# Layer norm: variance plus epsilon, power and shift in a row on GpSimd

**Profile.** One profiled execution on the slowest core, in us unless ns is written; L12 is line 12 of the kernel. 1 busy time (PEld: TensorE's weight loads), 2 busy tenths in 40 slices (PEclk: granted clock), 3 DMA queues, 4 the chain that ended last, 5 costly groups with the idle time before them and its releaser, 6 DMA issues.

```text
span 1107.1 us, 18196 instructions
## 1 busy us (share of the span) xinstructions
PE 986.6 (89%) x5894; PEld 861.1 (78%) x5894; DVE 805.6 (73%) x1785; ACT 414.1 (37%) x1025; POOL 451.7 (41%) x633
## 2 busy tenths in 40 slices
PE   5899958999993889999998999999899999999876
PEld 4677736777773788888887888888788898888755
DVE  5767886656659867777775877777677777777676
ACT  5133354333324333333332333334233433333553
POOL 6965163111106643433433333433343343475452
PEclk9999969999996999999999999999999999999898
DMA  9410101111103001011011011011010010011002
GB/s 349 152 64 36 58 1 58 58 58 57 67 1 144 11 1 58 1 39 59 1 40 60 1 39 58 1 38 59 2 39 18 41 39 1 30 55 33 1 1 76
DMA packets 12046, 52.71 MB, mean 48 GB/s; under 512 B 1712, under 2 KB 2096, under 8 KB 8880
## 3 DMA queue, kind: packets, MB, share of 16 engines
q1 hardware_dynamic: 11952, 51.47, 13.0%
HBM read 49.37 MB, written 2.10 MB: 46 GB/s over the span
## 4 chain that ended last, share of the span: by engine, by line
PE 67%; DVE 18%; issue 8%; POOL 4%; ACT 2%; DMA 0%; DVEq 0%; ACTq 0%; SPq 0%; POOLq 0%
PE bank L1172 16%; PE bank L1174 16%; PE bank L1173 15%; PE bank L1277 5%; PE bank L1278 5%; DVE q_by_sin L1026 3%; PE bank L1440 2%; PE bank L1400 2%; PE bank L1283 2%; PE bank L1284 2%; DVE pT_lo L1030 2%; DVE q_by_cos L1021 2%; DVE stats L796 2%; DVE stats L811 1%; DVE xn_lo L832 1%
## 5 line engine op out<-in xcount | busy, mean ns | idle before, releaser
L598 POOL TENSOR_SCALAR probs<-probs,row_inv 128x128 f32<-128x128 f32 (+1 forms) x256 | 104.9, 433 | 140.0 <-DVE row_inv L1145 140.0
L557 POOL TENSOR_TENSOR qT<-q_by_cos,q_by_sin 128x512 f32<-128x512 f32 x64 | 82.5, 1290 | 194.8 <-DVE q_by_sin L1026 194.8
L736 ACT ACTIVATE probs<-probs,neg_max 128x128 f32<-128x128 f32 (+1 forms) x256 | 113.6, 445 | 97.5 <-DVE neg_max L1055 97.5
L1021 DVE TENSOR_TENSOR q_by_cos<-bank,cos_sin_T 128x512 f32<-128x512 f32 x64 | 44.2, 691 | 108.7 <-PE bank L1174 107.2
L1400 PE MATMUL bank<-ident,probs 128*128 128x128 f32 x384 | 60.8, 284 | 34.8 <-DVE pT_lo L1030 27.1
L1026 DVE TENSOR_TENSOR q_by_sin<-bank,cos_sin_T 64x512 f32<-64x512 f32 x128 | 88.2, 689 | 4.0
L722 ACT ACTIVATE pT_hi<-bank 128x512 fp32r<-128x512 f32 x96 | 57.2, 597 | 71.2 <-PE bank L1400 71.2
L1172 PE MATMUL bank<-xn_hi,qkv_odd_hi 128*128 128x256 f32 x256 | 74.7, 292 | 5.9 <-issue 5.9
L1047 DVE CUSTOM_DVE_ANT_0 probs<-bank,masks 128x128 f32<-128x128 f32 (+1 forms) x256 | 78.0, 351 | 1.5 <-PE bank L1440 0.5
L728 ACT ACTIVATE oT_hi<-bank 128x512 fp32r<-128x512 f32 x64 | 37.6, 588 | 109.7 <-PE bank L1174 109.6
L1400 PEld LDWEIGHTS bank<-ident,probs 128*128 128x128 f32 x384 | 44.4, 144 | 43.0 <-DVE pT_lo L1030 34.6
(11 more groups left out here) (182 smaller groups left out, 3308.5 us busy)
## 6 DMA issues: line engine op xcount, KB each, us to landing
f_raw<-f_w SPq DMA_DIRECT2D x14, 768.0 KB, 4.4
wo_raw<-a_wo SPq DMA_DIRECT2D x8, 1024.0 KB, 4.8
qkv_even_raw<-l_qkv SPq DMA_DIRECT2D x4, 1536.0 KB, 7.5
qkv_odd_raw<-l_qkv SPq DMA_DIRECT2D x4, 1536.0 KB, 6.7
lwo_even_raw<-l_wo SPq DMA_DIRECT2D x4, 1024.0 KB, 4.8
lwo_odd_raw<-l_wo SPq DMA_DIRECT2D x4, 1024.0 KB, 4.8
a_raw<-a_w SPq DMA_DIRECT2D x8, 320.0 KB, 3.1
x<-x_in SPq DMA_DIRECT2D x8, 256.0 KB, 4.5
```

Of the source, the lines that this page charges most:

```text
L557: nc.gpsimd.tensor_tensor(qT[:, b % 2, :, 2 * j:2 * j + 2, :].rearrange("p t h c -> p h t c"), q_by_cos[:].rearrange("p (h t c) -> p h t c ...
L598: nc.gpsimd.tensor_scalar(probs[:, c], probs[:, c], row_inv[:, j:j + 1], 1.0, ALU.mult, ALU.mult).then_inc(probs_set, 1)
L736: nc.scalar.activation(probs[:, c], probs[:, c], ACT.Exp, bias=neg_max[:, j:j + 1], scale=SCALE, accum_out=row_sum[:, j:j + 1]).then_inc(e ...
L1021: nc.vector.tensor_tensor(by_cos, q, cos_sin_T[:, 0, None, :].to_broadcast([P, G // 2, 2 * P]), ALU.mult).then_inc(q_cos, 1)
```

**Old kernel.**

- median of 3 runs: 1110.93 us (1108.82 to 1111.33)
- span of the profiled execution: 1107.1 us
- TensorE matmul busy: 986.6 us (89%)
- TensorE weight load busy: 861.1 us (78%)
- VectorE busy: 805.6 us (73%)
- GpSimd busy: 451.7 us (41%)
- ScalarE busy: 414.1 us (37%)
- chain that ended last, by engine: PE 67%, DVE 18%, issue 8%, POOL 4%, ACT 2%
- mean granted TensorE clock: 0.970 of full speed

**Task.**

```python
def _layernorm(x, axis=-1, eps=1e-05):
    m = jnp.mean(x, axis=axis, keepdims=True)
    v = jnp.var(x, axis=axis, keepdims=True)
    return (x - m) / jnp.sqrt(v + eps)
```

**Patch.** The additions of epsilon and the shifts go from VectorE to GpSimd. There `minus_mean` and `var_eps` are made from the aggregated statistics, then the power, then the shift, in a row; VectorE's part of a norm ends with the aggregation, and it no longer waits for `rstd`. The shift was one instruction on VectorE (a product of three); it is two on GpSimd. The semaphore `ln_var` now counts two for each pair of tiles.

```diff
+        minus_mean = sb(ctx, "minus_mean", [P, 2, TILES])
...
-                        pool.wait_ge(ln_var, (k - 1) * CHUNKS + s + 1)
+                        pool.wait_ge(ln_mean, (k - 1) * TILES + 2 * s + 2)
+                        nc.gpsimd.tensor_scalar(minus_mean[:, 0, two], mean_var[:, two, 0], -1.0, 1.0,
+                                                ALU.mult, ALU.mult).then_inc(ln_var, 1)
+                        nc.gpsimd.tensor_scalar(var_eps[:, 0, two], mean_var[:, two, 1], LN_EPS, 1.0,
+                                                ALU.add, ALU.mult).then_inc(ln_var, 1)
+                        pool.wait_ge(ln_var, 2 * ((k - 1) * CHUNKS + s + 1))
                         nc.gpsimd.tensor_tensor(rstd[:, 0, two], var_eps[:, 0, two], minus_half[:], ALU.pow)\
                             .then_inc(ln_rstd, 1)
+                        pool.wait_ge(ln_rstd, (k - 1) * CHUNKS + s + 1)
+                        nc.gpsimd.tensor_tensor(shift[:, 0, two], minus_mean[:, 0, two], rstd[:, 0, two], ALU.mult)\
+                            .then_inc(ln_shift, 1)
...
-                        dve.wait_ge(ln_mean, (k - 1) * TILES + 2 * s + 2)
-                        nc.vector.tensor_scalar(var_eps[:, 0, 2 * s:2 * s + 2], mean_var[:, 2 * s:2 * s + 2, 1],
-                                                LN_EPS, None, ALU.add).then_inc(ln_var, 1)
...
-                def output_shift():
-                    if k and s < CHUNKS:
-                        dve.wait_ge(ln_rstd, (k - 1) * CHUNKS + s + 1)
-                        two = slice(2 * s, 2 * s + 2)
-                        nc.vector.scalar_tensor_tensor(out=shift[:, 0, two], in0=mean_var[:, two, 0], scalar=-1.0,
-                                                       in1=rstd[:, 0, two], op0=ALU.mult, op1=ALU.mult)\
-                            .then_inc(ln_shift, 1)
...
                 if k:
                     statistics()
                     new_statistics()
-                    output_shift()
                     low_parts(s)
-                    new_shift()
                 else:
                     new_statistics()
                     low_parts(s - 1)
-                    new_shift()
```

More of the change, by code:

```diff
@@ L418, in new_power @@
                         two = slice(2 * s - 2, 2 * s)
-                        pool.wait_ge(ln2_var, k * CHUNKS + s)
+                        pool.wait_ge(ln2_mean, k * TILES + 2 * s)
+                        nc.gpsimd.tensor_scalar(minus_mean[:, 1, two], mean_var2[:, two, 0], -1.0, 1.0,
+                                                ALU.mult, ALU.mult).then_inc(ln2_var, 1)
+                        nc.gpsimd.tensor_scalar(var_eps[:, 1, two], mean_var2[:, two, 1], LN_EPS, 1.0,
+                                                ALU.add, ALU.mult).then_inc(ln2_var, 1)
+                        pool.wait_ge(ln2_var, 2 * (k * CHUNKS + s))
                         nc.gpsimd.tensor_tensor(rstd[:, 1, two], var_eps[:, 1, two], minus_half[:], ALU.pow)\
                             .then_inc(ln2_rstd, 1)
+                        pool.wait_ge(ln2_rstd, k * CHUNKS + s)
+                        nc.gpsimd.tensor_tensor(shift[:, 1, two], minus_mean[:, 1, two], rstd[:, 1, two], ALU.mult)\
+                            .then_inc(ln2_shift, 1)
                 output_power()
@@ L814, in new_statistics @@
                             nc.vector.bn_aggr(mean_var2[:, t, :], stats2[:, t, :]).then_inc(ln2_mean, 1)
-                        dve.wait_ge(ln2_mean, k * TILES + 2 * s)
-                        nc.vector.tensor_scalar(var_eps[:, 1, 2 * s - 2:2 * s], mean_var2[:, 2 * s - 2:2 * s, 1],
-                                                LN_EPS, None, ALU.add).then_inc(ln2_var, 1)
-                def output_shift():
-                    if k and s < CHUNKS:
-                        dve.wait_ge(ln_rstd, (k - 1) * CHUNKS + s + 1)
-                        two = slice(2 * s, 2 * s + 2)
-                        nc.vector.scalar_tensor_tensor(out=shift[:, 0, two], in0=mean_var[:, two, 0], scalar=-1.0,
-                                                       in1=rstd[:, 0, two], op0=ALU.mult, op1=ALU.mult)\
-                            .then_inc(ln_shift, 1)
                 def low_parts(s):
@@ L833, in low_parts @@
                                                     xn_hi[:, :, c].bitcast(F32), ALU.subtract).then_inc(xn_lo_set, 1)
[L835 to L841, removed]
                 if k:
```

**After the run.** About level: a run takes 0.31% less time than it did.

| | before | after |
|---|---|---|
| median of 20 runs each | 1110.62 us | 1105.99 us |
| lowest to highest | 1106.27 to 1112.89 | 1103.57 to 1111.05 |
| ratio after to before, 95% interval | | 0.9969 (0.9957 to 0.9981) |
| span of the profiled execution | 1107.1 us | 1107.8 us |
| VectorE busy | 805.6 us | 786.1 us |

The kernel is 0.31% faster by the ratio, some 3.4 us (2.1 to 4.8); the means of the runs are 1110.13 and 1106.72 us, and the medians lie 4.6 us apart, within that interval. The profiled execution of after is one of its slower ones (it was timed at 1109.57 us), so the two spans say nothing; stretches of the trace have to be compared.

What follows compares the result with a forecast made beforehand. The prediction took a loop over token-tile pairs, paced by in-order VectorE, as the bound; 7.5 us off norms one to three, about 1 off the last and 1 given back made net minus 7.5: 1103.4 us, range 1097.5 to 1109.

Steps and rivals of the forecast that it cites:

- VectorE waits for the power: In a step of the last norm, VectorE sits idle 0.81 us until GpSimd's power is there; the change removes this.
- a shift blocked by GpSimd's additions: VectorE's second shift, reached after GpSimd began its residual addition, takes 1.10 us instead of 0.16; the change removes this.
- up to 1.3 us: In a step with both norms, the most time the change takes off VectorE, part of it lost to GpSimd's cycle.
- a small GpSimd instruction costs 0.15 us: Estimate for each of three added GpSimd instructions per power, between a 0.10 us memset and a 0.38 us scaling.
- a step about 5 us: In steps with both norms, GpSimd's own cycle of powers and residual additions becomes the limit at about 5 us.
- about 2.4: GpSimd's two powers with their small instructions in a step take about 2.4 us, beside 2.49 us of additions.
- 0.7 to 1 us: Gain per step in norms one, two and three, with about three such steps in each.
- 0.2 to 0.3 us longer: A norm's chain that meets no obstacle gets longer by some 0.2 to 0.3 us through the added GpSimd instructions.
- The sum: Norms one to three save 7.5 us, the last about 1, the first gives about 1 back: net minus 7.5 us.
- minus 1 for the last: In the last norm three stalls of 0.81 us go, of which TensorE's matmuls leave about 1 us gain.
- The 1 us that the first norm was to give back: The first norm, on a GpSimd chain, loses about 1 us through the change.
- The way to the other side: Small GpSimd instructions cost 0.38 us, sixteen norm steps grow 0.7 us less stalls saved, ending near 1114 us; slower: chance 0.07.

**Why the prediction had the sign right and the size about twice too large.**

The forecast was 1103.4 us, 0.68% under the first median of 1110.93; the measured median is 1105.99 us and the ratio 0.9969, a gain of 0.31%, less than half of that (the medians alone, 1110.62 and 1105.99 us, give 0.42%).

**Main cause: GpSimd's queue became the limit, and kept about half of what VectorE had been given.** A norm step (two pairs of tiles) had been set by VectorE, at 5.50 us in norm 1. With two rows (negated mean, sum with epsilon, power, shift) and the two residual additions GpSimd now needs 5.65 us and waits for no other engine. A step of that kind could only lose; the gain that is left comes from steps in which VectorE has other work as well, which fell from 6.92 to 5.66 us in norm 1 and from 7.46 to 6.89 us in norm 2. With the negated mean and the sum with epsilon put back on VectorE, and only power and shift on GpSimd, the kernel took 1101.42 us (ratio 0.9933); with one small instruction more in each GpSimd row it took 1112.57 us (1.0026, interval 0.9998 to 1.0053). Among runs with the same mean granted TensorE clock, 0.970 of full speed, the gain is 3.0 us for the full change and 5.5 us with the two put back. One or two instructions of 0.19 us per row decide the whole gain.

**That VectorE waits for the power, 0.81 us, and for a shift blocked by GpSimd's additions, 1.10 us instead of 0.16: held as a reading, not as the whole gain.** In the kernel after neither wait is left. But moving the sum with epsilon alone, with most of those waits in place, gave 1105.55 us (0.9972), about as much as the full change. The prediction gave that sum no weight beyond its place in VectorE's "up to 1.3 us"; it cost VectorE 0.19 us each time, twice a step, and in norm 2 of the kernel before it took 0.92 us beside GpSimd's addition. Shift and epsilon each gain when moved with few instructions (0.67% and 0.28%); moved together, with a negated mean besides, they gain 0.31%.

**That a small GpSimd instruction costs 0.15 us and a step about 5 us: this is the step that failed.** It measured 0.19 us, with a pause of 0.08 us ahead of it in its row, 0.27 us in all. Two rows take 152.09 - 149.02 = 3.07 us where "about 2.4" was said, and the step is 5.65 us, which is longer than VectorE's 5.50 us. That GpSimd's cycle would become the limit was right; its length was not. And the cycle was not compared with the step of 5.50 us that it replaced: even about 5 us would have left some 0.5 us in such a step, where 0.7 to 1 us had been forecast. That a chain of aggregation, power and shift would get 0.2 to 0.3 us longer was short as well: at the end of the kernel it went from 1.21 to 1.98 us, 0.35 us of that a hold-up.

**The sum.** Minus 2.5 us was forecast for each of norms one, two and three, and minus 1 for the last. The profiled executions show, by stretch, norm one 35.2 to 34.3 us, norm two 39.7 to 40.2, and norms three and four together 80.4 to 78.9: minus 1.9 us, not minus 8.5. The last norm had four waits of 0.80 to 0.82 us before the change, not three, and it runs behind TensorE's matmuls up to 1098.8 us, as forecast. In norm two the chain that ended last runs through GpSimd's queue from the first row to the clearing of `acc` behind the norm. The same stretches give minus 6.1 us for power and shift alone, minus 3.1 for epsilon alone, minus 1.5 where the attention layer's last slots were left as before, and plus 1.4 for the extra instruction. The ratios of the timed runs, taken of 1110.5 us, say minus 3.4 for the full change and then, in the same order, minus 7.4, 3.1 and 3.8, and plus 2.9. The 1 us that the first norm was to give back can't be read: the stretch up to the end of layer 0 differs by 2.0 us between two kernels with the same code there.

**The way to the other side** was small instructions of 0.38 us each, which would make every norm step GpSimd's. The steps did become GpSimd's, at 0.27 us each; one more of them in each row took the whole gain back (1.0026, 0.9998 to 1.0053). That the sign held owes something to luck: the steps with other work on VectorE, which the prediction did not single out, paid for the others.

**What stays open.** The feed-forward layer, whose instructions the change does not touch, took 158.4 us in the profiled execution after and 155.1 us before, with two stretches of lower TensorE clock (below), where the kernel before has one, at the start of the layer. That is one execution of each. On average the clock is no cost of the change: the mean granted clock is 0.9667 of full speed in 20 runs of the kernel after and in 25 of the kernel before, and at 0.970 the change gained 3.0 us (1107.5 to 1104.4), nearly the 3.4 us of the ratio. Whether the longer pauses of TensorE in that layer belong to the change no run here settles.

**What to carry to other kernels.**

Before work is moved to an idle engine, write out that engine's whole cycle in the loop that it joins, each tiny instruction with its pause, and compare it with the cycle that now sets the pace: here 5.65 us stood against 5.50 us. Move no more than that cycle has room for: power and shift on GpSimd, with the shift's two cheap inputs left on VectorE, gained 0.67% instead of 0.31%. An engine that is 42% busy over the span, as GpSimd after the change, can be full in the stage that counts.

**What the runs showed of the hardware.**

GpSimd and VectorE hold each other up in both directions. In the kernel before, VectorE's 128x2 sum with epsilon took 0.92 us beside GpSimd's addition, instead of 0.17, and ended at 342.05 us, where that addition ended at 342.02; the statistics of two tiles beside such additions in norm 1 kept their 1.27 us. The other way round, in the kernel after, the last negated mean on GpSimd took 0.54 us instead of 0.19 while VectorE added two tensors in SBUF. The Trainium skill, "SBUF — State Buffer", section "Who interferes with whom", says that the two engines share one pair of ports, held for a whole instruction by the one that issues first, and that VectorE contends for it with two SBUF inputs, if GpSimd reads SBUF, or in a two-port mode. This trace agrees in the 0.54 us, and in the 0.92 us as far as the held instruction ended with the other; that the sum ran in a two-port mode no run here shows.

The feed-forward layer takes its hidden tiles in seven pairs, and TensorE's program branches at the start of each. TensorE's pause before the third and the fourth pair was 1.64 and 1.59 us before, and 2.08 and 2.46 us after, where the profile names nothing that it waited for. Two windows around these pauses, kernel before (us, busy us of PE, PEld, DVE, ACT and POOL with counts, granted clock, DMA share, GB/s):

```profile
209.00:224.00 15.00, 13.36 (x59) 10.34 (x58) 7.39 (x13) 4.93 (x6) 2.91 (x2) 1.00 0.16 55
236.00:251.00 15.00, 13.41 (x58) 10.26 (x57) 7.80 (x13) 3.35 (x5) 2.91 (x2) 1.00 0.06 22
```

and the kernel after:

```profile
209.00:224.00 15.00, 12.92 (x51) 9.85 (x50) 6.12 (x12) 2.90 (x5) 2.91 (x2) 0.89 0.02 7
236.00:251.00 15.00, 12.54 (x48) 9.51 (x47) 5.65 (x10) 2.14 (x5) 2.90 (x2) 0.89 0.01 2
```

The granted clock stayed at full speed (2.4 GHz) after the shorter pauses and fell to half (1.2 GHz) for part of the window after the longer ones, 0.89 on average; the 0.11 that is missing is worth 1.65 us of each 15 (an estimate). With epsilon alone moved a pause of 1.98 us was followed by such a fall, and one of 1.99 us was not; so the length of the pause alone does not decide it.
